# A top-32 selection on VectorE: its last marks of a group signal the group's end themselves, and its order counters are one pair per group of the loop's body

## The chip, the cores and the metric

The kernel runs on one core of one Trainium2 chip. The metric is the device time of one execution in microseconds (us); smaller is better.

## The reference, cut to what matters

The reference is one transformer layer on x of shape (2, 2048, 128): a modulated layer norm, a windowed nearest-neighbour attention, and a Fourier-mixed feed-forward part. The part that matters here is the choice of neighbours: for each row and each of 8 heads, the 32 nearest of the 64 preceding rows.

```python
query_sparse = relu(einsum('btd,nde->btne', x, enc_q))          # 8 heads of 16
k_windows = q_h[:, idx, :]                                      # the 64 rows before each row
dist = sqrt(((k_windows - q_h[:, :, None, :])**2 * m_h).sum(-1) + 1e-08)
neg_d, loc = top_k(-dist, 32)
infl = exp(-topd);  infl = infl / (infl.sum(-1, keepdims=True) + 1e-08)
context = einsum('btk,btkd->btd', infl, neighbor_v)
context = context + gate * 0.1 * (q_unit @ (hebb_U[h] @ hebb_V[h]))
outs.append(q_h * context)
...
x = x + ga * (stack(outs) @ decoder)
x = x + gb * ffn(layernorm(x) * (1 + cb) + sb)
```

## The kernel before

The 4096 rows are cut into 32 tiles of 128 (the code calls a tile's index i and its parity e). Each tile is handled in two groups, u = 0 and 1, so there are 64 groups, n = 2i + u. A group is a score array S of 128 partitions by 4 blocks (GB = 4) of 67 columns.

Five engines each run an instruction list of their own, with the order written out by hand in a function `body(i, e)` per engine. `run` unrolls the first two tiles, loops over the middle ones with two bodies per pass of the loop (14 passes), and unrolls the last ones. Engines wait for each other by semaphores only; a `wait_ge` holds back everything behind it on its engine.

For one group the work goes like this:

- GpSimd (POOL) spreads the queries (`expand`, tile A, L369); TensorE (PE) computes the scores into PSUM (`scores`, L944 to L950); ScalarE (ACT) copies them into S (`scores`, L499). That copy waits until the group two before it has been taken (`group_taken`).
- VectorE (DVE) finds the 32 largest of each row in `take8`: 4 rounds of 4 MAX8 (L828, 8 largest of a block into `first8` or `top8`) and 4 MATCH_REPLACE8 (L831, which replaces these 8 by a mark in R; each is preceded by a short MATCH_VALUE_LOAD). Each MAX8 raises `top8_found`, each replace raises `marked`, and VectorE waits for its own counters to keep the order. After round 0 it raises `first8_ready`.
- From `first8_ready` on, GpSimd subtracts (`distance`, tile Y, L377) and ScalarE takes the logarithm, the root and the exponential (L540, L546, L552).
- After the group's last round VectorE runs `end_group` (L835): it waits until all its marks are in, clears both counters after every second group (L840, L841), waits for the next group's scores and for the weights of the group before last (`group_ready`), and raises `group_taken` (L843).
- GpSimd's `weigh` (L389, tile W) waits for the exponential and for `group_taken` and multiplies Y by the marks R. TensorE transposes the result (`weights_t`, L989), ScalarE copies it (WT, L570), and TensorE forms denominators and contexts (L1002, L1010).

For every tile GpSimd also refines a reciprocal and forms the product O (L395 to L419); TensorE runs the decoder (L1028, L1030), the transposition of the second norm (L1036) and the feed-forward part (L1043 to L1045). For every second tile (e = 0) TensorE adds norms and values (L1020, L1021, L981), and one tile later GpSimd adds two products of the Hebbian term (L426, L429). All of this stands between the steps above, in a fixed order on each engine.

Of the kernel before, what the change touches and what calls it, by code (L numbers as in the profile page):

```python
# [29 lines left out]
GB = 4  # L30
# [6 lines left out]
PAIRS = B * T // P  # L37
# [6 lines left out]
ROUNDS = TOPK // 8  # L44
OUTSIDE = -2.0 ** 60
TAKEN = -2.0 ** 100
# [22 lines left out]
def build(nc, x, weights, consts, out):  # L69
    ctx = ExitStack()  # L70
    with ctx:
        def sb(name, shape, dt=F32):
            return ctx.enter_context(nc.sbuf_tensor(name, shape, dt))

        def sem(name):
            return ctx.enter_context(nc.semaphore(name))
# [5 lines left out]
        def co(name):  # L82
            a, w = CONST_COLS[name]
            return CO[:, a:a + w]

        def we(name):
            a, w = WEIGHT_COLS[name]
            return WE[:, a:a + w]
# [39 lines left out]
        R = sb("R", [P, 2, GB, SPAN])  # L128
# [91 lines left out]
        group_taken = sem("group_taken")  # L220
# [7 lines left out]
        v_copied = sem("v_copied")  # L228
        context_ready = sem("context_ready")

        top8_found = sem("top8_found")
        marked = sem("marked")

        den_summed = sem("den_summed")
        den_ready = sem("den_ready")
# [29 lines left out]
        def need(eng, s, value):  # L265

            if not isinstance(value, int) or value > 0:
                eng.wait_ge(s, value)  # L268

        def known(k, count):  # L270

            return not isinstance(k, int) or 0 <= k < count
# [71 lines left out]
        def _(pool):  # L344
# [35 lines left out]
            def weigh(n, e, u):  # L380

                if known(n, 2 * PAIRS):
                    need(pool, exp_ready, n + 1)
                    need(pool, group_taken, n + 1)
                    need(pool, wt_ready, n - 3)
                    w = W[:, e, u]
                    frame = bass.AP(tensor=w.tensor, offset=w.offset + e * RUN + u * ROWS,
                                    ap=[list(w.ap[0]), [P + STEP, GB], [1, SPAN]])
                    g.tensor_tensor(frame, Y[:, u], R[:, u], ALU.mult).then_inc(weights_ready, 1)  # L389
# [41 lines left out]
            def body(i, e):  # L431
                weigh(2 * i - 1, 1 - e, 1)
                expand(i + 1, 1 - e, 0)
                distance(2 * i, 0)
                expand(i + 1, 1 - e, 1)
                if isinstance(i, int) and i == 0:
                    for w in range(AHEAD, B * UNITS):
                        squares(w)
                if e == 1:
                    hebbian(i - 1)  # L440
                weigh(2 * i, e, 0)
                distance(2 * i + 1, 1)
                refined(i - 1)
                scaled(i - 1)
                gated(i - 1, 1 - e)
# [10 lines left out]
        def _(act):  # L456
# [38 lines left out]
            def scores(n, u):  # L495
                if known(n, 2 * PAIRS):
                    need(act, scores_ready, n + 1)
                    need(act, group_taken, n - 1)
                    a.activation(S[:, u], pS[u], ACT.Copy).then_inc(scores_copied, 1)  # L499

            def hidden(b):
# [185 lines left out]
        def _(dve):  # L687
            v = nc.vector
            steps = [0]

            def then(ins):

                steps[0] += 1
                ins.then_inc(dve_step, 1)
                dve.wait_ge(dve_step, steps[0])
# [20 lines left out]
            def signal(b):  # L716

                dve.wait_ge(q_ready, (b + 1) * UNITS)
                v.tensor_reduce(sig[:, 0, b:b + 1], qsum[:, b:b + 1], AX, ALU.add)
                then(v.tensor_reduce(sig[:, 1, b:b + 1],  # L720
                                     Q[:, b * TP:b * TP + T].rearrange("p (n e) -> p n e", e=8)[:, :, 7], AX, ALU.add))
                then(v.tensor_scalar(sig[:, 0, b:b + 1], sig[:, 0, b:b + 1], 1.0 / T, None, ALU.mult))
                v.scalar_tensor_tensor(sig[:, 2, b:b + 1], sig[:, 1, b:b + 1], 0.5 / (T // 8), sig[:, 0, b:b + 1],
                                       ALU.mult, ALU.add).then_inc(signal_ready, 1)

            def metric(b):

                dve.wait_ge(softplus_ready, b + 1)
                then(v.scalar_tensor_tensor(met[:, 4, b:b + 1], met[:, 0, b:b + 1], 0.0, met[:, 3, b:b + 1],
                                            ALU.max, ALU.add))  # L730
                v.tensor_scalar(HM2[:, b], co("head"), met[:, 4, b:b + 1], 2.0, ALU.mult,
                                ALU.mult).then_inc(metric_ready, 1)
                dve.wait_ge(q2_ready, b * UNITS + 1)
                key_norms(b, 0, UNIT)

            def key_norms(b, start, end):
                part = slice(b * TP + start, b * TP + end)
                v.tensor_scalar(QM2[:, part], Q2[:, part], met[:, 4, b:b + 1], None,  # L738
                                ALU.mult).then_inc(key_norms_ready, 1)

            def other_key_norms(b):
                dve.wait_ge(padded, 3 * (b + 1))
                key_norms(b, UNIT, TP)
# [24 lines left out]
            for b in range(B):  # L768
                last = v.tensor_copy(silu_rows[:, b], silu_c[:, 3, b:b + 1].to_broadcast([P, P]))
            last.then_inc(silu_ready, 1)  # L770
            moments1(0)
            for w in range(B * UNITS):
# [6 lines left out]
                if w == 0:  # L779
# [3 lines left out]
                    for j, add in ((0, 0.0), (1, 1.0), (3, 0.0), (4, 1.0)):  # L783
                        last = v.tensor_scalar(mod[:, j], pm[:, j], add, None, ALU.add)
# [14 lines left out]
            def fold():  # L799

                for b in range(B):
                    v.tensor_tensor(DEC[:, b], we("decoder"), gates[:, 0, b], ALU.mult)
                    v.tensor_tensor(FB[:, b], we("bias"), gates[:, 1, b], ALU.mult)
                dve.wait_ge(ff_product, 2)
                for b in range(B):
                    v.tensor_tensor(FF[:, b], bank[5][:, 0:D], gates[:, 1, b], ALU.mult)
                dve.wait_ge(heb_product, 1)
                v.tensor_tensor(HEB[:], bank[5][:, D:D + HD].rearrange("p (h d) -> p h d", h=1).to_broadcast([P, NH, HD]),
                                co("head").rearrange("p (h d) -> p h d", d=1).to_broadcast([P, NH, HD]),
                                ALU.mult).then_inc(setup_done, 1)  # L810

            def group_ready(n):


                if known(n, 2 * PAIRS):
                    need(dve, scores_copied, n + 1)
                    need(dve, weights_ready, n - 1)

            def take8(r, u):


                src = R if r else S
                found = top8 if r else first8[:, u]
                before = u * GB * ROUNDS
                for k in range(GB):
                    if r:
                        dve.wait_ge(marked, before + GB * (r - 1) + k + 1)
                    v.max(found[:, k], src[:, u, k]).then_inc(top8_found, 1)  # L828
                for k in range(GB):
                    dve.wait_ge(top8_found, before + GB * r + k + 1)  # L830
                    v.match_replace(R[:, u, k], found[:, k], src[:, u, k], TAKEN).then_inc(marked, 1)  # L831
                if r == 0:
                    dve.sem_inc(first8_ready)

            def end_group(n, u):  # L835

                if known(n, 2 * PAIRS):
                    dve.wait_ge(marked, (u + 1) * GB * ROUNDS)
                    if u:
                        dve.sem_clear(marked)  # L840
                        dve.sem_clear(top8_found)  # L841
                    group_ready(n + 1)
                    dve.sem_inc(group_taken)  # L843

            def body(i, e):
                n = 2 * i
                more = known(i, PAIRS)
                if isinstance(i, int) and i == 0:
                    group_ready(n)
                end_group(n - 1, 1)  # L850
                if more:
                    take8(0, 0)
                    take8(1, 0)
                if isinstance(i, int) and i == 1:
                    metric(1)
                    other_key_norms(1)
                if more:
                    take8(2, 0)
                if isinstance(i, int) and i == 0:
                    fold()  # L860
                if more:
                    take8(3, 0)
                if isinstance(i, int) and i == 0:
                    signal(1)
                end_group(n, 0)
                if more:
                    take8(0, 1)
                    take8(1, 1)
                    take8(2, 1)
                    take8(3, 1)  # L870

            run(dve, body)

        @block.tensor
# [258 lines left out]
```

## Time and profile before

| what | value |
|---|---|
| median of 3 runs | 426.51 us (425.6 to 426.72) |
| the profiled execution | 426.44 us |
| its span, first to last instruction | 424.6 us |
| mean granted TensorE clock | 0.851 |
| VectorE busy | 373.7 us, 88% of the span |
| TensorE, ScalarE, GpSimd busy | 76%, 68%, 64% |

The profiled execution is 0.07 us from the median, so its span and the 1.84 us around it can be used for sums against either. Busy time does not count waits, branches and semaphore instructions, which an engine's sequencer handles; rows of the sequencer carry a q (DVEq). The granted clock is a share of TensorE's full 2.4 GHz; half of it is 1.2 GHz.

### The profile page before, as it was taken

The numbers are of one execution on the slowest core, as the hardware profiler recorded it, in microseconds if no ns is written. First come the engines' busy times: TensorE is split into PE (matmuls) and PEld (weight loads), VectorE is DVE, ScalarE is ACT, GpSimd is POOL, SyncE is SP. The second block draws the span as 40 slices with busy tenths as digits, with TensorE's granted clock in tenths as the row PEclk, the third lists the DMA queues.
The fourth block names the chain that finished last, engine by engine and source line by source line (L and its number), as shares of the span: only waits on it lengthen the run. The fifth ranks groups of instructions, "written<-read, shape, count | busy, mean of one in ns | idle before, by whom it ended". The sixth has DMA issues, their size and how long they took to land.

```text
span 424.6 us, 19244 instructions
## 1 busy us (share of the span) xinstructions
PE 320.9 (76%) x6074; PEld 223.9 (53%) x6074; DVE 373.7 (88%) x3209; ACT 290.5 (68%) x969; POOL 272.7 (64%) x437
## 2 busy tenths in 40 slices
PE   3858767777776879688877878887879787787764
PEld 2524544555554546465655546554656465554653
DVE  4996999999999999999999999999999999999930
ACT  2583755867777756767787767776776778676753
POOL 2253486766778674867776766868495877676541
PEclk9986686979899987968899878898896989987865
DMA  8302110202020200102020202020110202020000
GB/s 265 77 5 74 44 38 3 86 7 83 6 83 6 83 6 30 60 0 83 6 83 6 83 6 83 6 83 6 52 37 10 79 0 90 0 83 8 10 6 14
DMA packets 20947, 19.07 MB, mean 45 GB/s; under 512 B 1984, under 2 KB 20544, under 8 KB 20928
## 3 DMA queue, kind: packets, MB, share of 16 engines
q1 hardware_dynamic: 20352, 17.31, 12.0%
q10 hardware_dynamic: 576, 1.52, 1.0%
q8 instruction: 10, 0.16, 0.2%
q14 instruction: 9, 0.07, 0.1%
HBM read 3.62 MB, written 2.10 MB: 13 GB/s over the span
## 4 chain that ended last, share of the span: by engine, by line
DVE 80%; PE 7%; issue 5%; DMA 3%; ACT 2%; DVEq 2%; POOL 0%; SPq 0%; POOLq 0%
DVE R L831 45%; DVE top L828 22%; DVE first L828 9%; DMA X<-x 2%; PE bank L965 2%; PE bank L909 1%; DVEq L268 1%; DVE QM L738 1%; DVE XN L712 1%; PE bank L1043 1%; PE bank L989 1%; DVEq L843 1%; PE bank L1002 0%; DMA KN<-QM 0%; ACT WT L570 0%
## 5 line engine op out<-in xcount | busy, mean ns | idle before, releaser
L831 DVE MATCH_REPLACE8 R<-top,R 128x67 f32<-128x67 f32 x768 | 154.5, 213 | 0.0
L828 DVE MAX8 top<-R 128x8 f32<-128x67 f32 x768 | 117.1, 215 | 0.0
L389 POOL TENSOR_TENSOR W<-Y,R 128x268 f32<-128x268 f32 x64 | 48.3, 754 | 88.2 <-DVEq L843 44.8
L369 POOL TENSOR_TENSOR A<-Q,HM 128x512 f32 (+1 forms) x64 | 69.5, 1086 | 10.6 <-PE bank L950 6.9
L989 PE MATMUL bank<-CO,W 128*128 128x128 f32 x256 | 42.9, 293 | 38.4 <-POOL W L389 38.4
L828 DVE MAX8 first<-S 128x8 f32<-128x67 f32 x256 | 39.6, 217 | 25.9 <-DVE R L831 23.4
L499 ACT ACTIVATE S<-bank 128x268 f32<-128x268 f32 x64 | 25.0, 390 | 54.2 <-PE bank L950 35.4
L831 DVE MATCH_VALUE_LOAD R<-top,R 128x8 f32 x768 | 60.8, 79 | 0.0
L944 PE MATMUL bank<-KN,CO 128*32 128x268 f32 x512 | 51.0, 477 | 4.3 <-DMA KN<-QM 4.1
L989 PEld LDWEIGHTS bank<-CO,W 128*128 128x128 f32 x256 | 30.3, 148 | 44.5 <-issue 37.1
L831 DVE MATCH_REPLACE8 R<-first,S 128x67 f32<-128x67 f32 x256 | 51.5, 213 | 0.0
L950 PE MATMUL bank<-KQ,A 128*32 128x67 f32 x2048 | 47.1, 238 | 0.0
L1002 PE MATMUL bank<-WT,CO 128*32 128x128 f32 x512 | 28.9, 363 | 23.6 <-ACT WT L570 23.6
L570 ACT ACTIVATE WT<-bank 128x512 f32<-128x512 f32 x64 | 38.3, 599 | 8.8 <-PE bank L989 7.4
L377 POOL TENSOR_TENSOR Y<-first,S 128x268 f32<-128x268 f32 x64 | 41.2, 643 | 0.1
L950 PEld LDWEIGHTS bank<-KQ,A 128*32 128x32 f32 x2048 | 35.9, 118 | 9.3 <-issue 2.6
L1002 PEld LDWEIGHTS bank<-WT,CO 128*32 128x32 f32 x512 | 16.2, 138 | 32.6 <-ACT WT L570 32.0
L1010 PEld LDWEIGHTS bank<-WT,V 128*32 128x32 f32 x2048 | 31.9, 140 | 0.6
L1010 PE MATMUL bank<-WT,V 128*32 128x32 f32 x2048 | 30.8, 226 | 0.0
L540 ACT ACTIVATE Y<-Y 128x268 f32<-128x268 f32 x64 | 27.2, 426 | 3.3 <-POOL Y L377 0.7
L552 ACT ACTIVATE Y<-Y 128x268 f32<-128x268 f32 x64 | 26.8, 419 | 1.1
L546 ACT ACTIVATE Y<-Y 128x268 f32<-128x268 f32 x64 | 27.0, 421 | 0.6
(126 smaller groups left out, 679.0 us busy)
## 6 DMA issues: line engine op xcount, KB each, us to landing
KQ<-Q SPq DMA_DIRECT2D x32, 160.0 KB, 2.0
KN<-QM SPq DMA_DIRECT2D x32, 160.0 KB, 2.1
HV<-HT SPq DMA_DIRECT2D x16, 160.0 KB, 2.1
X<-x SPq DMA_DIRECT2D x8, 256.0 KB, 7.8
out<-OUT SPq DMA_DIRECT2D x32, 64.0 KB, 1.6
CO<-consts ACTq DMA_DIRECT2D x1, 537.5 KB, 7.0
WE<-weights ACTq DMA_DIRECT2D x1, 449.0 KB, 4.6
WE<-weights ACTq DMA_DIRECT2D x1, 433.5 KB, 7.8
```

The source lines that it names most:

```text
L369: g.tensor_tensor(A[:, u].rearrange("p s k (h t) -> p (s k) h t", t=ROWS), q, m.to_broadcast([P, RUNS, NH, ROWS]), ALU.mult).then_inc(expa ...
L377: g.tensor_tensor(Y[:, u], first8[:, u, :, 0:1].to_broadcast([P, GB, SPAN]), S[:, u], ALU.subtract).then_inc(dist2_ready, 1)
L389: g.tensor_tensor(frame, Y[:, u], R[:, u], ALU.mult).then_inc(weights_ready, 1)
L540: a.activation(Y[:, u], Y[:, u], ACT.Ln, bias=1e-8).then_inc(chain, 1)
L570: a.activation(WT[:, :, u].rearrange("p k g h t -> p k (g h t)"), pW[u], ACT.Copy, scale=1.0 / TAKEN).then_inc(wt_copied, 1)
L828: v.max(found[:, k], src[:, u, k]).then_inc(top8_found, 1)
L831: v.match_replace(R[:, u, k], found[:, k], src[:, u, k], TAKEN).then_inc(marked, 1)
L944: t.matmul(pS[u][g * SROWS:(g + 1) * SROWS], co("minus_head"), spans, start=True, stop=False)
L950: last = t.matmul(pS[u][g * SROWS:(g + 1) * SROWS, k], A[:, u, g, k], KQ[:, e, start:start + SPAN], start=False, stop=(k == GB - 1))
L989: last = t.transpose(pW[u][:, k], W[:, e, u, k], ident)
L1002: last = t.matmul(pD[a * PQ:(a + 1) * PQ, :], ones[:, s, :], by_segment[:, :, :, 2 * a + s, :], start=(s == 0), stop=(s == 1))
L1010: last = t.matmul(pC[a * PQ:(a + 1) * PQ, g * PQ:(g + 1) * PQ], V[:, g, s, a * PQ:(a + 1) * PQ], rows[:, :, g, 2 * a + s, :], start=(s == ...
```

## The change

VectorE's functions are rewritten. `end_group` goes: the four replaces of the last round raise `group_taken` themselves, so that a group counts 4 in it, and the waits on it in GpSimd's `weigh` and ScalarE's `scores` are scaled to match. The two order counters become four pairs, one for each group of the loop's body (slot 2e + u). A new `retire` waits for the previous group's counters to be full and clears them; it is called in round 1 of the next group, between that round's MAX8 and its replaces. `group_ready` stays ahead of each group and now ends with an increment of a new semaphore that nobody waits for.

```diff
-        top8_found = sem("top8_found")
-        marked = sem("marked")
+        top8_found = [sem(f"top8_found{k}") for k in range(4)]
+        marked = [sem(f"marked{k}") for k in range(4)]
+        group_begun = sem("group_begun")
...
-                    need(pool, group_taken, n + 1)
+                    need(pool, group_taken, GB * n + GB)
...
-                    need(act, group_taken, n - 1)
+                    need(act, group_taken, GB * n - GB)
...
             def group_ready(n):
                 if known(n, 2 * PAIRS):
                     need(dve, scores_copied, n + 1)
                     need(dve, weights_ready, n - 1)
+                    dve.sem_inc(group_begun)
+            def retire(n, slot):
+                if known(n, 2 * PAIRS):
+                    dve.wait_ge(marked[slot], GB * (ROUNDS - 1))
+                    dve.sem_clear(marked[slot])
+                    dve.wait_ge(top8_found[slot], GB * ROUNDS)
+                    dve.sem_clear(top8_found[slot])
-            def take8(r, u):
+            def take8(r, u, slot, last=None):
...
                 for k in range(GB):
                     if r:
-                        dve.wait_ge(marked, before + GB * (r - 1) + k + 1)
-                    v.max(found[:, k], src[:, u, k]).then_inc(top8_found, 1)
+                        dve.wait_ge(marked[slot], GB * (r - 1) + k + 1)
+                    v.max(found[:, k], src[:, u, k]).then_inc(top8_found[slot], 1)
+                if last is not None:
+                    retire(last, (slot - 1) % 4)
                 for k in range(GB):
-                    dve.wait_ge(top8_found, before + GB * r + k + 1)
-                    v.match_replace(R[:, u, k], found[:, k], src[:, u, k], TAKEN).then_inc(marked, 1)
+                    dve.wait_ge(top8_found[slot], GB * r + k + 1)
+                    v.match_replace(R[:, u, k], found[:, k], src[:, u, k],
+                                    TAKEN).then_inc(group_taken if r == ROUNDS - 1 else marked[slot], 1)
...
-            def end_group(n, u):
-                if known(n, 2 * PAIRS):
-                    dve.wait_ge(marked, (u + 1) * GB * ROUNDS)
-                    if u:
-                        dve.sem_clear(marked)
-                        dve.sem_clear(top8_found)
-                    group_ready(n + 1)
-                    dve.sem_inc(group_taken)
...
+                for u in range(2):
+                    if known(i, PAIRS):
+                        group_ready(n + u)
+                        take8(0, u, 2 * e + u)
+                        take8(1, u, 2 * e + u, n + u - 1)
```

The one-time steps of the first tiles (`metric`, `other_key_norms`, `fold`, `signal`) keep their places between the same rounds.

## Rows read from the trace of the kernel before

**Rows 1.** The page: busy time by engine; the chain that ended last, by engine.
```profile
PE 320.9 (76%) x6074; PEld 223.9 (53%) x6074; DVE 373.7 (88%) x3209; ACT 290.5 (68%) x969; POOL 272.7 (64%) x437
...
DVE 80%; PE 7%; issue 5%; DMA 3%; ACT 2%; DVEq 2%; POOL 0%; SPq 0%; POOLq 0%
```
**Rows 2.** Waits over the span: who for whom, total us, times, longest us.
```profile
POOL W L389 <- DVEq L843: 44.8, 32, 2.2
...
DVE first L828 <- DVE R L831: 23.4, 62, 0.5
```
**Rows 3.** Timeline of VectorE, two group boundaries: start us, us, instruction, idle before.
```profile
151.13 0.62 DVE L828 MAX8 first<-S 128x8 f32<-128x67 f32 x4 [0.26 <-DVE R L831]
...
152.32 0.21 DVE L831 MATCH_REPLACE8 R<-first,S 128x67 f32<-128x67 f32 x1
152.45 0.61 DVE L828 MAX8 top<-R 128x8 f32<-128x67 f32 x4
152.97 0.07 DVE L831 MATCH_VALUE_LOAD R<-top,R 128x8 f32 x1
...
156.24 0.21 DVE L831 MATCH_REPLACE8 R<-top,R 128x67 f32<-128x67 f32 x1
156.97 0.62 DVE L828 MAX8 first<-S 128x8 f32<-128x67 f32 x4 [0.51 <-DVE R L831]
```
**Rows 4.** The chain through the second boundary: start us, us, piece.
```profile
156.58 0.05 DVEq L841
...
156.66 0.06 DVEq L268
...
156.88 0.09 issue
```
**Rows 5.** VectorE's sequencer: duration ns, first and last start us, in two windows.
```profile
L833 DVEq EVENT_SEMAPHORE  x1: 21/21/21, 151.8 to 151.8; - x1
...
L287 DVEq MOVE  x1: 36/36/36, 156.1 to 156.1; - x1
```
**Rows 6.** Timeline of GpSimd: weighings of groups 3, 11, 15, 18, 19, 21, 23, 27, 63.
```profile
65.72 0.75 POOL L389 TENSOR_TENSOR W<-Y,R 128x268 f32<-128x268 f32 x1 [1.55 <-DVEq L843]
...
111.41 0.75 POOL L389 TENSOR_TENSOR W<-Y,R 128x268 f32<-128x268 f32 x1
...
134.25 0.75 POOL L389 TENSOR_TENSOR W<-Y,R 128x268 f32<-128x268 f32 x1 [1.04 <-DVEq L843]
...
151.26 0.76 POOL L389 TENSOR_TENSOR W<-Y,R 128x268 f32<-128x268 f32 x1 [0.69 <-DVEq L843]
...
157.10 0.75 POOL L389 TENSOR_TENSOR W<-Y,R 128x268 f32<-128x268 f32 x1 [1.22 <-DVEq L843]
...
170.32 0.75 POOL L389 TENSOR_TENSOR W<-Y,R 128x268 f32<-128x268 f32 x1 [2.82 <-ACT Y L552]
...
179.95 0.75 POOL L389 TENSOR_TENSOR W<-Y,R 128x268 f32<-128x268 f32 x1 [0.16 <-DVEq L843]
...
203.26 0.75 POOL L389 TENSOR_TENSOR W<-Y,R 128x268 f32<-128x268 f32 x1 [0.19 <-ACT Y L552]
...
408.25 0.75 POOL L389 TENSOR_TENSOR W<-Y,R 128x268 f32<-128x268 f32 x1 [1.64 <-ACT Y L552]
```
**Rows 7.** Timeline of TensorE: two transpositions of weights (groups 19 and 20).
```profile
157.98 1.11 PE L989 MATMUL bank<-CO,W 128*128 128x128 f32 x4 [1.47 <-POOL W L389]
...
167.12 0.60 PE L989 MATMUL bank<-CO,W 128*128 128x128 f32 x4
```
**Rows 8.** Stretches of e = 0 tiles: length, busy us by engine, granted clock, DMA.
```profile
65.57:76.99 11.42, 9.69 (x173) 6.93 (x177) 10.64 (x96) 7.85 (x29) 7.39 (x12) 0.70 0.02 4
...
111.27:122.70 11.43, 9.83 (x193) 7.22 (x194) 10.65 (x97) 8.50 (x31) 7.44 (x13) 0.85 0.04 14
134.12:145.54 11.42, 9.07 (x193) 6.58 (x193) 10.64 (x96) 9.29 (x32) 7.39 (x12) 1.00 0.10 37
...
385.29:396.47 11.18, 9.65 (x157) 7.04 (x157) 10.64 (x97) 7.48 (x27) 7.41 (x12) 0.69 0.04 10
```

More of the change, by code:

```diff
@@ L823, in take8 @@
                 found = top8 if r else first8[:, u]
-                before = u * GB * ROUNDS
                 for k in range(GB):
                     if r:
-                        dve.wait_ge(marked, before + GB * (r - 1) + k + 1)
-                    v.max(found[:, k], src[:, u, k]).then_inc(top8_found, 1)
+                        dve.wait_ge(marked[slot], GB * (r - 1) + k + 1)
+                    v.max(found[:, k], src[:, u, k]).then_inc(top8_found[slot], 1)
+                if last is not None:
+                    retire(last, (slot - 1) % 4)
@@ L845, in body @@
             def body(i, e):
                 n = 2 * i
[L847 to L870, printed above, removed]
+                for u in range(2):
[3 more added lines that the diff above has]
+                        take8(1, u, 2 * e + u, n + u - 1)
+                    if isinstance(i, int) and i == 1 and u == 0:
+                        metric(1)
+                        other_key_norms(1)
+                    if known(i, PAIRS):
+                        take8(2, u, 2 * e + u)
+                    if isinstance(i, int) and i == 0 and u == 0:
+                        fold()
+                    if known(i, PAIRS):
+                        take8(3, u, 2 * e + u)
+                    if isinstance(i, int) and i == 0 and u == 0:
+                        signal(1)
```

## The prediction, made before the changed kernel was run

> **What bounds the kernel now.** The page comes first. VectorE is busy 88% of the span, and the chain that ended last runs over it for 80%; no other engine passes 76% [rows 1]. That reads as a VectorE-bound kernel, and the waits seem to agree: the first MAX8 of a group stood idle 62 times, 23.4 us together, and each time what ended the wait was VectorE's own replace before it [rows 2]. The timeline shows the two kinds of gap: 0.26 us ahead of an odd group, 0.51 us where counters are also cleared [rows 3].
>
> A chain that ended last names one path, though, and does not say how close the second is. So the next view was the waits of GpSimd's weighing, where VectorE's result goes back into the other engines. It waited for `group_taken` 32 times of 64 [rows 2]; in the others something else came last. In order of time [rows 6] there is a pattern of four groups, one pass of the loop. The weighing of group 19 begins at 157.10. TensorE transposes its result at 157.98 and comes to that of group 20 only at 167.12, without waiting for it: in those 9.14 us it is paced by its own list (contexts, scores, feed-forward, norms, values) [rows 7]. The exponential of group 21 queues behind that on ScalarE, so weighing 21 waits for ScalarE and begins at 170.32. From there GpSimd works off its list almost without a break until weighing 23 at 179.95, where it waited for VectorE for 0.16 us and no more. From 19 to 23 took 22.85 us; without VectorE it would have taken 22.69. That second chain passes through no step of VectorE, and it is nearly as long as VectorE's own four groups.
>
> How long it is depends on TensorE's granted clock in the e = 0 tile. The stretches shown have 0.70, 0.85 and 1.00 of 2.4 GHz [rows 8], that is, it stood at 1.2 GHz for part of the first two. Of 15 such stretches, the first and last shown, 8 have 0.69 or 0.70, 4 have 0.85 and 3 have 1.00. The chain measured from weighing to weighing, less the waits for VectorE in it [rows 6]: clock 0.70, 19 to 23, 22.69 us, and 23 to 27, 23.31 us with none; 0.85, 11 to 15, 22.84 - 1.04 = 21.80; 1.00, 15 to 19, 22.85 - 0.69 - 1.22 = 20.94 at most.
>
> **The change, part by part.** *The wait for the group's last marks and the clears at its end go.* Nothing of that work is put elsewhere on the path, except the clears, below. Gone are 23.4 us of gaps [rows 2], and also the overlap that the gaps cost: inside a group a MAX8 starts 0.13 us after the last replace started, while that replace lasts 0.21 [rows 3], so 0.08 us more for each of 62 boundaries, 5.0 us. Together 28.4 us on VectorE, 0.46 per group.
>
> *`group_ready` stays at the boundary.* Its register operations, its waits and the increment of `group_begun` stand where the old ones stood, 0.31 us from 156.66 to the MAX8 at 156.97 [rows 3, 4]. I cost it at nothing, because the sequencer runs ahead of the engine: the increment after round 0 was made at 151.80 [rows 5], 0.05 us after that round's last MAX8 ended (151.13 + 0.62), while its last replace began only at 152.32 [rows 3]. So there are about 0.5 us of cover for 0.31. If the cover were gone it would cost 0.31 + 0.08 a group. At the loop's branch it is thin: the branch's last register move ends at 156.14 [rows 5], 0.31 more is 156.45, and the engine could begin at 156.24 + 0.13 = 156.37 [rows 3]. That is 0.08 us, 14 times, 1.1 us.
>
> *`retire`, two waits and two clears between the MAX8 and the replaces of round 1, 63 times.* The last mark of round 0 is in at 152.53 and seen 0.05 later. A clear with its pause takes 0.08 (156.58 to 156.66) [rows 4], two take 0.16, and 0.09 passes until the engine starts [rows 4]: 152.83, against 152.97 at which the first replace of the round is loaded anyway [rows 3]. There is 0.14 us to spare, so I take nothing. What waits behind the retire is that replace, and behind it the whole group. The trace shows no clear while the engine is busy; bounds: nothing, and, if a clear holds until the engine is empty, 153.06 (152.45 + 0.61) + 0.05 + 0.16 + 0.09 = 153.36, which is 0.39 us late per group. I take the lower end, since increment and branch of the same sequencer were not held [rows 5].
>
> On this the Trainium skill has a rule that speaks against the change (Perfetto Trace Analysis, "Identifying Dependency Chains"): an instruction with several conditions may have EventSemaphore instructions put ahead of it. Such an instruction took 0.02 us here [rows 5]; with two of them and their pauses in the retire the spare 0.14 us is about used up, and the sum would stay.
>
> *`group_taken` from the replaces.* Weighing and copy see it 0.17 to 0.43 us sooner after the last replace, by the boundary's sequencer steps (0.26 - 0.09; 156.88 less 156.24 + 0.21) [rows 3, 4]. The scaled thresholds may add a register operation to GpSimd's and ScalarE's lists; one of VectorE's lasts 0.06 [rows 4], at most 3 weighings x 15 x 0.06 = 2.7 us if bare, nothing if done ahead, which I take, as at the boundary.
>
> *VectorE alone*, then: 28.4 - 1.1 = 27.3 us, or 426.44 - 27.3 = 399.1 us. Its four groups would take 2 x 11.42 [rows 8] - 2 x (0.26 + 0.51) - 4 x 0.08 + 0.08 = 21.1 us.
>
> **Where the gain goes.** A pass can't be shorter than the second chain. From weighing 3 (65.72) to weighing 63 (408.25) there are 15 passes, 342.53 us, 22.84 each [rows 6]. With the same mix of clocks a pass saves 22.84 - 22.69 = 0.15 us eight times, 1.04 us four times, and at full clock, where VectorE's 21.1 is the longer, 1.74 us three times: 1.2 + 4.2 + 5.2 = 10.6 us. Ahead of weighing 3 three boundaries shrink, 3 x 0.46 = 1.4 us, and that weighing has 1.55 us of waiting to give. Behind weighing 63 nothing changes: it waited for ScalarE, not for VectorE [rows 6]. In all 12.0 us, **414.4 us**. The rest of VectorE's 27 us comes back as a new wait: its first MAX8 for ScalarE's copy of the scores, some 15 us.
>
> Its own bounds: with half of the low-clock passes at 23.31 the sum is 9.5 us (416.9); if every pass were a low-clock one it is 15 x 0.15 + 1.4 = 3.7 (422.7); if none were, 27.3 (399.1). The mix can shift, as shorter passes put TensorE's waits elsewhere. I expect it to stay about as it is, since the waits ahead of the slow stretches (for O, for W, for WT) belong to the second chain.
>
> **The rivals.**
> - *VectorE stays the bound*, 399.1 us (398 to 407). It needs TensorE at full clock in nearly all e = 0 tiles. For it: TensorE would wait less. Against it: 12 of 15 have a low stretch now, and weighing 23 had 0.16 us to give. 15%.
> - *The clears hold until the engine is empty*, 0.39 us a group: four groups take 22.66, the saving is 15 x 0.18 + 1.4 = 4.1 us, 422.3 us. 5%.
> - *Slower: the retire's waits and clears are four separate steps behind an empty engine.* In place of 0.39 it is 0.39 + two more steps of 0.02 [rows 5] to 0.06, each with a pause of 0.03 [rows 4], 0.49 to 0.57 us a group, between MAX8 and replace of round 1. Four groups then take 23.06 to 23.38, 0.22 to 0.54 more than now, and 15 passes of that make 430 to 435 us. It decides from (22.84 - 21.1) / 4 = 0.435 us a group on. Against it: the run-ahead of the sequencer [rows 5]. 6%.
> - *The change doesn't do what it says*: the first MAX8 of a group still starts only when the last replace is through and the boundary's steps follow one another, so the gaps stay, 425.5 to 427.5 us. Against it: the MAX8 of a next round starts before the replace's end. 6%. In the Trainium skill (VectorE: DVE Perf Modes, "The DRAIN you can't avoid") a following instruction can't issue until the pipe is empty, and a semaphore between instructions costs nothing extra; by that rule this rival holds. The trace disagrees: gaps of 0.26 and 0.51 us where it waits for its own semaphore, and a start 0.08 us ahead of the end where that wait was long met.
>
> **How the numbers follow.** The forecast has 68%, within 408 to 421 us. A measurement of this kernel can tell about 0.3%, 1.3 us, from no change. Faster: the forecast, VectorE as the bound, and held clears, 88%; same 6%; slower 6%. The range runs from VectorE's own bound, 399, to every pass at low clock, 423; it leaves out the two last rivals and the edges of the others, under 20%.
>
> **What would show it.** Right: the gaps of 0.26 and 0.51 are gone between groups that wait for nothing; the first MAX8 waits for ScalarE's S instead, some 15 us; VectorE's busy time stays near 374 us; the weighings of groups 7, 11, 15 and so on hardly wait for VectorE, and their distances are 21 to 23 us, by the clock. The retire's place: the first replace of round 1 starts 0.13 us after that round's last MAX8 starts. Wrong: idle time ahead of that replace (held clears); gaps of 0.2 us or more at every boundary (run-ahead missing); or no waits of VectorE at all, with passes of 21.1 us (then the second chain was shorter than I read it, or the clock rose).

## The result, and the profile after

The changed kernel took 407.15 us, median of 4 runs (405.58 to 408.9), beside 426.62 us for the kernel before (4 runs, 425.6 to 427.33). The ratio is 0.9546, 95% interval 0.9524 to 0.9568: 19.5 us less, where the forecast was 12.0 less. The time lies between the band given with the forecast (408 to 421) and the rival in which VectorE stays the bound (398 to 407), so it alone does not say which of the two holds; the experiments do. The profiled execution took 407.19 us with a span of 405.3, against 426.44 and 424.6.

The page after, against [rows 1]: busy time by engine, and the chain that ended last, by engine.

```profile
PE 309.4 (76%) x6074; PEld 215.5 (53%) x6074; DVE 368.9 (91%) x3209; ACT 289.7 (71%) x969; POOL 272.4 (67%) x437
...
PE 38%; ACT 21%; POOL 17%; issue 13%; DVE 4%; DMA 3%; POOLq 2%; SPq 0%; ACTq 0%
```

VectorE is busier than ever as a share, 91%, and has all but left the chain that ended last: 80% before, 4% now. That chain now runs over TensorE, ScalarE and GpSimd. A high busy share alone would have named the wrong engine.

The waits after, against [rows 2] (who for whom, total us, times, longest):

```profile
POOL W L390 <- ACT Y L553: 59.1, 37, 6.3
...
DVE first L836 <- ACT S L500: 8.8, 10, 2.7
POOL W L390 <- DVE R L841: 8.3, 3, 4.1
```

The 62 waits of the first MAX8 for VectorE's own replace (23.4 us) are gone; instead it waits 10 times for ScalarE's S. The weighing waits for the exponential. One of the three waits in the last row is the weighing of group 21 at 162.93; the last mark of that group was in at 158.27 (158.07 + 0.20, below), so there the row names the wrong engine, and the exponential is what is left.

VectorE's timeline at two boundaries, against [rows 3]:

```profile
152.84 0.20 DVE L841 MATCH_REPLACE8 R<-top,R 128x67 f32<-128x67 f32 x1
152.97 0.60 DVE L836 MAX8 first<-S 128x8 f32<-128x67 f32 x4
...
154.15 0.20 DVE L841 MATCH_REPLACE8 R<-first,S 128x67 f32<-128x67 f32 x1
154.28 0.60 DVE L836 MAX8 top<-R 128x8 f32<-128x67 f32 x4
154.80 0.06 DVE L841 MATCH_VALUE_LOAD R<-top,R 128x8 f32 x1
...
158.07 0.20 DVE L841 MATCH_REPLACE8 R<-top,R 128x67 f32<-128x67 f32 x1
158.20 0.60 DVE L836 MAX8 first<-S 128x8 f32<-128x67 f32 x4
```

At both boundaries the MAX8 starts 0.13 us after the last replace started, as inside a group; 0.26 and 0.51 us of idle time are gone, and the overlap of 0.07 us is back. The sequencer at the first of them, against [rows 5] (duration in ns, first and last start):

```profile
L818 DVEq EVENT_SEMAPHORE  x1: 50/50/50, 152.4 to 152.4; - x1
...
L826 DVEq EVENT_SEMAPHORE_RANGE_CLEAR  x1: 54/54/54, 154.5 to 154.5; - x1
```

L818 is the increment of `group_begun`: made at 152.4, about 0.5 us before the MAX8 that it precedes in the program. L826 is the second clear of the retire. It starts at 154.5, to a tenth, and takes 0.05, so with 0.09 for the engine's start the replaces could have begun at about 154.65; the first of the round is loaded at 154.80. The lines of the retire's two waits (L823, L825) have no row of their own.

The passes, from weighing to weighing. First GpSimd's weighings of groups 3, 19, 21, 23, 27 and 63, against [rows 6]:

```profile
64.05 0.75 POOL L390 TENSOR_TENSOR W<-Y,R 128x268 f32<-128x268 f32 x1
...
150.96 0.76 POOL L390 TENSOR_TENSOR W<-Y,R 128x268 f32<-128x268 f32 x1
...
162.93 0.75 POOL L390 TENSOR_TENSOR W<-Y,R 128x268 f32<-128x268 f32 x1 [2.69 <-DVE R L841]
...
172.80 0.75 POOL L390 TENSOR_TENSOR W<-Y,R 128x268 f32<-128x268 f32 x1 [0.40 <-ACT Y L553]
...
194.78 0.75 POOL L390 TENSOR_TENSOR W<-Y,R 128x268 f32<-128x268 f32 x1
...
388.47 0.75 POOL L390 TENSOR_TENSOR W<-Y,R 128x268 f32<-128x268 f32 x1
```

From weighing 3 to 63 it is 324.42 us, before 342.53: 18.1 of the 19.3 us by which the span shrank. Of these the last pass alone gave 3.6 (22.92 to 19.36). The start gave 1.67 (64.05 against 65.72), and behind weighing 63 it is 0.48 longer (16.83 against 16.35).

A pass cut in two halves at its second weighing, so the first half of the pass from 19 to 23 is 19 to 21. Windows of the first halves, before: length, busy us by engine, granted clock, DMA; one row of each clock and the sum over all 15.

```profile
111.41:123.73 12.32, 10.31 (x195) 7.52 (x195) 11.54 (x106) 9.36 (x33) 7.40 (x12) 0.86 0.09 33
134.25:145.68 11.43, 9.07 (x193) 6.58 (x193) 10.65 (x97) 9.29 (x33) 7.39 (x13) 1.00 0.11 42
157.10:170.32 13.22, 11.11 (x193) 7.98 (x193) 12.44 (x114) 9.32 (x33) 7.39 (x12) 0.74 0.08 31
...
sum 189.61, PE 158.53 PEld 114.40 DVE 178.18 ACT 140.46 POOL 110.94; mean PE 10.57 PEld 7.63 DVE 11.88 ACT 9.36 POOL 7.40
```

The same after:

```profile
129.00:141.34 12.34, 10.29 (x195) 7.30 (x194) 12.34 (x113) 9.53 (x34) 7.38 (x12) 0.86 0.10 36
...
194.78:206.21 11.43, 9.29 (x195) 6.80 (x195) 11.43 (x106) 9.08 (x33) 7.40 (x13) 1.00 0.11 39
215.83:229.19 13.36, 11.64 (x195) 8.31 (x195) 12.46 (x115) 9.25 (x33) 7.38 (x12) 0.74 0.09 34
...
sum 178.26, PE 146.11 PEld 105.77 DVE 177.35 ACT 139.34 POOL 111.01; mean PE 9.74 PEld 7.05 DVE 11.82 ACT 9.29 POOL 7.40
```

At each clock a first half is as long after as before: 13.2 and 13.4 us at 0.74, 12.4 and 12.3 at 0.86, 11.4 and 11.4 at 1.00. What changed is how many there are of each: 8, 4 and 3 before, 1, 6 and 8 after. With the lengths of before, the mix after gives 13.23 + 6 x 12.38 + 8 x 11.43 = 178.95, against 178.26 measured. So 10.7 of the 11.35 us that the first halves gave go with the mix of clocks. The second halves gave 6.76 us (152.92 to 146.16), of which the last one, with the shorter list behind the last groups, 1.68 (9.81 to 8.13). In them a low clock has become more frequent, 8 of 15 below 1.00 where it was 6. One of each, before and after:

```profile
170.32:179.95 9.63, 6.84 (x180) 4.65 (x180) 8.86 (x81) 7.20 (x26) 8.78 (x14) 1.00 0.16 56
162.93:172.80 9.87, 8.26 (x181) 5.52 (x181) 8.54 (x78) 7.20 (x26) 8.79 (x15) 0.83 0.15 51
```

So the stretches at low clock moved as well as grew rarer: no pass before was free of them, and 13 of 15 after still hold one.

### The profile page after: what moved, and what is told of

It reads as the page before. It is cut to its first block, busy times and chain, and to the rows that moved or that the text cites. A ratio compares the mean times of both kernels' runs of the same rounds, so it can differ in the third digit from the quotient of the medians.

```text
span 405.3 us, 19262 instructions
## 1 busy us (share of the span) xinstructions
PE 309.4 (76%) x6074; PEld 215.5 (53%) x6074; DVE 368.9 (91%) x3209; ACT 289.7 (71%) x969; POOL 272.4 (67%) x437
## 4 chain that ended last, share of the span: by engine, by line
PE 38%; ACT 21%; POOL 17%; issue 13%; DVE 4%; DMA 3%; POOLq 2%; SPq 0%; ACTq 0%
PE bank L937 6%; ACT WT L571 5%; PE bank L943 5%; POOL W L390 4%; POOL A L370 3%; PE bank L995 3%; POOL Y L378 3%; PE bank L1003 3%; PE bank L1036 3%; PE bank L982 3%; PE bank L1029 2%; ACT Y L553 2%; DMA X<-x 2%; PE bank L958 2%; ACT Y L547 2%
## 5 line engine op out<-in xcount | busy, mean ns | idle before, releaser
L390 POOL TENSOR_TENSOR W<-Y,R 128x268 f32<-128x268 f32 x64 | 48.5, 758 | 68.1 <-ACT Y L553 59.1
L370 POOL TENSOR_TENSOR A<-Q,HM 128x512 f32 (+1 forms) x64 | 69.4, 1085 | 10.7 <-PE bank L943 7.0
L982 PE MATMUL bank<-CO,W 128*128 128x128 f32 x256 | 41.7, 287 | 32.7 <-POOL W L390 32.5
L937 PE MATMUL bank<-KN,CO 128*32 128x268 f32 x512 | 50.0, 468 | 4.9 <-DMA KN<-QM 4.6
L500 ACT ACTIVATE S<-bank 128x268 f32<-128x268 f32 x64 | 24.9, 389 | 38.4 <-PE bank L943 33.3
L982 PEld LDWEIGHTS bank<-CO,W 128*128 128x128 f32 x256 | 29.4, 145 | 38.8 <-issue 34.5
L995 PE MATMUL bank<-WT,CO 128*32 128x128 f32 x512 | 25.8, 331 | 24.7 <-ACT WT L571 24.7
L995 PEld LDWEIGHTS bank<-WT,CO 128*32 128x32 f32 x512 | 14.6, 126 | 33.1 <-ACT WT L571 32.8
L1003 PEld LDWEIGHTS bank<-WT,V 128*32 128x32 f32 x2048 | 30.1, 133 | 0.3
L1003 PE MATMUL bank<-WT,V 128*32 128x32 f32 x2048 | 29.5, 219 | 0.0
```

What stands on the lines that cost most here:

```text
L370: g.tensor_tensor(A[:, u].rearrange("p s k (h t) -> p (s k) h t", t=ROWS), q, m.to_broadcast([P, RUNS, NH, ROWS]), ALU.mult).then_inc(expa ...
L937: t.matmul(pS[u][g * SROWS:(g + 1) * SROWS], co("minus_head"), spans, start=True, stop=False)
L982: last = t.transpose(pW[u][:, k], W[:, e, u, k], ident)
L995: last = t.matmul(pD[a * PQ:(a + 1) * PQ, :], ones[:, s, :], by_segment[:, :, :, 2 * a + s, :], start=(s == 0), stop=(s == 1))
L1003: last = t.matmul(pC[a * PQ:(a + 1) * PQ, g * PQ:(g + 1) * PQ], V[:, g, s, a * PQ:(a + 1) * PQ], rows[:, :, g, 2 * a + s, :], start=(s == ...
```

## The experiments

Two theories stood against each other. A: the time after is the second chain's (weighing, TensorE's list, exponential, weighing), and its length goes with the clock. B: VectorE still sets it, with less at the boundary. Ratios are to the kernel before.

**One round less for VectorE**, in the changed kernel and in the one before.

```diff
-ROUNDS = TOPK // 8
+ROUNDS = TOPK // 8 - 1
...
-                        take8(3, u, 2 * e + u)
```

> This kernel is the changed one with VectorE's fourth round left out (it keeps the 24 nearest rows, not 32), so VectorE has 1.31 us less work in each of 64 groups, 84 us in all, and every other engine the same. If the second chain (GpSimd, TensorE, ScalarE) sets the pass after the change, the time falls only by the start, the passes that VectorE bounded and the tail: 395 to 405 us, and VectorE waits for ScalarE's S or GpSimd's W in nearly every group. If VectorE still sets it, a pass is 4 x 3.92 = 15.7 us and the time is 320 to 335 us.

> The kernel before with VectorE's fourth round left out (24 nearest rows, not 32). Second chain: the old boundary no longer matters, the time is within 4 us of the changed kernel with three rounds, 395 to 408 us, though VectorE was 88% busy and on 80% of the chain that ended last. VectorE as the only bound: 84 us less than before, 340 to 345 us.

Measured: 404.54 us (402.82 to 406.26), ratio 0.9501 (0.9453 to 0.955), and 402.91 (399.94 to 405.88), ratio 0.9463 (0.9381 to 0.9545). The waits of the first:

```profile
POOL W L390 <- ACT Y L553: 62.4, 37, 4.6
DVE first L836 <- ACT S L500: 60.2, 31, 3.2
...
DVE first L836 <- POOL W L390: 28.3, 15, 2.6
```

VectorE's busy time fell from 368.9 to 288.1 us, and 81 us less work bought 2.6 us, which is inside the spread of the runs; the rest turned into waits for S and for W. From weighing 3 to 63 it bought nothing, 325.55 us beside 324.42:

```profile
sum 325.55, PE 260.36 PEld 183.21 DVE 238.01 ACT 248.47 POOL 240.63; mean PE 17.36 PEld 12.21 DVE 15.87 ACT 16.56 POOL 16.04
```

So the second chain is there, in both kernels: with VectorE out of the way they take the same time within their spreads. In the changed kernel it sets nearly all of the time; theory B falls. The kernel before with one round less also tells something of the clock. It keeps the old boundary and the old signals, yet its first halves, cut in the same way, have 1 at low clock, 4 in the middle and 10 at full. So the other mix doesn't need the new signals: it comes also where VectorE merely has less to do.

**The wait for the last marks, put back alone**, ahead of the increment in `group_ready`; the clears stay in the retire.

```diff
                     need(dve, weights_ready, n - 1)
+                    need(dve, group_taken, GB * n)
                     dve.sem_inc(group_begun)
```

> The changed kernel with one wait put back: ahead of each group VectorE waits until all earlier groups are taken, that is, for its own last replaces. The clears stay inside round 1. If the wait for the last marks was what cost the time, each boundary costs 0.26 + 0.08 us again, a pass of VectorE is 21.1 + 1.4 = 22.4 us or a little more, and the time is 417 to 424 us. If the clears' leaving the boundary was what gained, it stays within 2 us of 407.

Measured: 413.34 us (412.25 to 414.94), ratio 0.9713 (0.9683 to 0.9743), between the two expectations and in neither. VectorE at a boundary:

```profile
152.82 0.21 DVE L842 MATCH_REPLACE8 R<-top,R 128x67 f32<-128x67 f32 x1
153.18 0.62 DVE L837 MAX8 first<-S 128x8 f32<-128x67 f32 x4
```

and its share of the chain:

```profile
DVE 84%; PE 7%; issue 3%; DMA 3%; ACT 1%; DVEq 0%; SPq 0%; POOL 0%; another core or an unknown queue 0%
```

Without the wait this MAX8 would start 0.13 us after the replace, at 152.95; it starts at 153.18. At 56 of 62 boundaries it is 0.35 to 0.38 us. The wait costs 0.23 us a group, not the 0.34 expected; behind it stands only the increment, where the old boundary had register steps too. Even so VectorE sets the end again. Of the 19.5 us, 6.2 hang on the wait (413.34 against 407.15). The other 13.3 come with the steps behind the old wait and the clears, which this run doesn't part: with VectorE as the bound in both kernels a pass takes 21.92 us here and took 22.84 before, 0.92 less in each of 15.

**The clears back at the boundary**, the retire called ahead of round 0.

```diff
+                        retire(n + u - 1, (2 * e + u - 1) % 4)
                         take8(0, u, 2 * e + u)
-                        take8(1, u, 2 * e + u, n + u - 1)
+                        take8(1, u, 2 * e + u)
```

> The changed kernel with the two waits and two clears moved from round 1 back to the group's boundary, behind group_ready. No wait for the last marks. If the sequencer's run-ahead of about 0.5 us covers what stands there, 0.31 + 0.16 = 0.47 us fits, the boundary stays without a gap except at the loop's branch (0.1 to 0.25 us, 14 times) and the time is 406 to 410 us. If clears hold until the engine is empty, each boundary costs 0.3 us or more and it is 415 us or more.

Measured: 408.24 us (407.02 to 408.98), ratio 0.9579 (0.956 to 0.9597), 1.1 above the changed kernel with intervals that overlap, as expected. The second chain sets the time here too, so what VectorE loses at a boundary has to be read from the trace. At 38 of 62 boundaries the MAX8 starts 0.12 or 0.13 us after the last replace, as inside a group: without a wait for the group's last mark the clears and their waits cost nothing there. Of the 13 boundaries with the loop's branch, 8 have 0.39 to 0.43, the gap that was expected, and the others more:

```profile
148.26 0.23 DVE L841 MATCH_REPLACE8 R<-top,R 128x67 f32<-128x67 f32 x1
148.66 0.62 DVE L836 MAX8 first<-S 128x8 f32<-128x67 f32 x4 [0.17 <-DVE top L836]
```

**The Hebbian step ahead of a weighing** on GpSimd, to shorten its stretch of the second chain: in the changed kernel, in the one before, and with one round less.

```diff
+                if e == 1:
+                    hebbian(i - 1)
...
-                if e == 1:
-                    hebbian(i - 1)
```

> The changed kernel with GpSimd's two Hebbian products (L426, L429 of the kernel before, 1.5 us) moved in every second tile from between the weighings of groups 4k+1 and 4k+2 to ahead of weighing 4k+1, where GpSimd waits 2.2 to 4 us for ScalarE's exponential. Second chain: GpSimd's unbroken stretch from weighing 4k+1 to 4k+3 falls from 9.5 to about 8 us, the chain by up to 1.2 us a pass, until VectorE's 21.1 us bounds: 396 to 402 us. If VectorE or TensorE alone set the pass of the changed kernel: 406 to 409 us, no change against it.

> The same move in the kernel before, where VectorE's 22.8 us a pass bound and the second chain had 0 to 2 us of slack. Expected 424 to 426.5 us: next to nothing, since VectorE's four groups and their boundaries stay. If the gain of the move is independent of VectorE it is 418 or less.

> The changed kernel with the Hebbian products early and without VectorE's fourth round (24 nearest rows, not 32), so that the second chain stands alone. If GpSimd's stretch is in that chain, the pass falls by about 1 to 1.2 us against the three-round kernel without the move: 386 to 392 us. If the chain runs through TensorE and ScalarE only, it stays at 402 to 405.

Measured: 405.88 us (404.85 to 407.2), ratio 0.9521 (0.9488 to 0.9554); 426.91 (425.77 to 427.95), ratio 1.0018 (1.0001 to 1.0036); 398.95 (398.56 to 399.35), ratio 0.9367 (0.9336 to 0.9397). The first missed: 1.3 us, within the spread, in place of 5 or more. In the kernel before the move bought nothing, as expected (0.4 us above the range given). The waits of the first show why it missed:

```profile
POOL W L390 <- ACT Y L553: 38.5, 38, 2.4
POOL QI L427 <- ACT IQ L598: 24.5, 16, 5.2
```

What the weighing saves of its wait for the exponential (59.1 to 38.5), the moved step spends on a new wait for ScalarE's IQ. The third fell between its two expectations, 5.6 us below the run with one round less, so the place of that step counts for something once VectorE is out of the way, but it isn't what the chain hangs on.

**TensorE kept at work while it waits**: four matmuls into an unused part of a bank ahead of its wait for WT, four ahead of its wait for O, for each tile; nothing reads them. The wait for `den_ready` moves ahead of the first four.

```diff
-                    need(pe, wt_copied, 2 * i + 2)
                     need(pe, den_ready, i)
+                    for _ in range(4):
+                        t.matmul(bank[5][:, 3 * P:4 * P], ident, co("same_head"), start=True, stop=True)
+                    need(pe, wt_copied, 2 * i + 2)
...
                     need(pe, out_ready, k)
+                    for _ in range(4):
+                        t.matmul(bank[7][:, 3 * P:4 * P], ident, co("same_head"), start=True, stop=True)
```

> The changed kernel with 4 additional matmuls of constants, their results unused, at two places where TensorE waits: ahead of the denominators (for WT, 0.7 to 1.0 us) and ahead of the decoder (for O, 0.9 us). They cost nothing at full clock if they fit the waits. If the granted clock in the e = 0 tiles decides how long the second chain is, and TensorE's waits go before its fall, the clock rises towards 1.00, the passes of 21.9 to 24.4 us become 21.1, and the time is 396 to 402 us. If the clock does not matter or does not rise: 407 to 412 us.

Measured: **394.61 us** (394.45 to 394.64), ratio 0.9265 (0.9243 to 0.9286), better than expected and the fastest of all versions that do the whole work. The pass from weighing 19 on:

```profile
147.24:168.27 21.03, 19.62 (x407) 15.11 (x406) 21.03 (x194) 16.46 (x57) 16.16 (x26) 1.00 0.13 45
```

The clock is 1.00 in all 15 passes, the length 21.03 (the first is 21.21, the last two 20.86 and 19.88), and VectorE is busy for all of it. It waits once:

```profile
DVE first L836 <- ACT S L500: 2.2, 1, 2.2
```

Now VectorE is the bound, at what the prediction had worked out for its four groups, 21.1. The 256 added matmuls (512 rows in the trace, two for each) cost nothing that can be seen, though TensorE is busy for 33 us more.

The same eight in the kernel before, the four ahead of WT alone in the changed one, all eight with one round less, and all eight with the Hebbian step moved:

> The kernel before with the same 8 additional matmuls. There VectorE's 22.8 us a pass set the time at any clock, so a higher clock shortens only the start and the end: 422 to 426 us. If the clock alone made the gain of the additional matmuls, independent of VectorE's boundary, it is 413 to 415 us.

> The changed kernel with only the 4 additional matmuls ahead of the denominators, where TensorE waits for ScalarE's WT. If that wait, in the middle of the stretch after which the clock falls, is enough to keep the clock, the time is 395 to 398 us; if the wait for O counts as much, some falls stay and it is 399 to 404; if neither place matters for the clock it is 407 or more.

> The changed kernel with the 8 additional matmuls and without VectorE's fourth round (24 nearest rows, not 32): the second chain alone, at full clock. From the kernel before I read 20.9 us a pass for it at clock 1.00, so it should be just under VectorE's 21.0 and the time 388 to 394 us, far from the 84 us that VectorE has less to do.

> The changed kernel with the 8 additional matmuls and with GpSimd's Hebbian products early. With the clock at 1.00 VectorE's four groups (21.0 us) already set the pass, so shortening GpSimd's part of the second chain gives nothing more: 393.5 to 395.5 us, as without it. If GpSimd's part still counted: 391 or less.

Measured: in the kernel before 425.38 us (423.77 to 429.07, 10 runs), ratio 1.0005 (0.9974 to 1.0037), nothing; WT alone 396.71 (396.64 to 402.53), ratio 0.9353 (0.928 to 0.9425), as its first expectation has it, with one of four runs at 402.53; one round less 392.79 (392.09 to 393.49), ratio 0.9216 (0.9189 to 0.9243), as expected; with the step moved 396.97 (396.89 to 396.99), ratio 0.9314 (0.9298 to 0.9329), a miss: it is 2.4 above the eight alone. Its passes are not longer (314.62 us from weighing 3 to 63, 314.34 without the move), as expected. 2.26 of the 2.4 us lie ahead of weighing 3 (65.19 against 62.93), where the moved step waits 5.2 us for IQ the first time. A pass of the kernel before with the eight, and its boundary wait:

```profile
156.75:179.60 22.85, 19.71 (x406) 15.14 (x406) 21.30 (x193) 16.66 (x58) 16.20 (x27) 1.00 0.12 42
```

```profile
DVE first L828 <- DVE R L831: 23.4, 62, 0.5
```

Two passes with WT alone, one at full clock and one with a fall:

```profile
211.59:232.60 21.01, 17.84 (x390) 13.32 (x390) 21.01 (x193) 16.44 (x57) 16.16 (x26) 1.00 0.13 45
232.60:254.35 21.75, 19.53 (x392) 14.98 (x392) 21.09 (x194) 16.23 (x57) 16.20 (x26) 0.92 0.12 44
```

And a pass with the eight and one round less:

```profile
166.89:187.96 21.07, 19.63 (x407) 15.11 (x406) 16.08 (x146) 16.50 (x57) 16.20 (x26) 1.00 0.13 45
```

The last row is the second chain by itself at full clock: 21.07, with VectorE busy for only 16.08 of it. VectorE's own pass is 21.03, so at full clock the two are equal. In the kernel before, VectorE with its boundaries needs 22.85, and a full clock buys nothing there. Alone the change is worth 19.5 us and the filled waits nothing that can be told; together they are worth 32 us (426.24 to 394.61).

## Why the prediction was right, and where it was off

- **What bounds the kernel**: right. VectorE filled 88% of the span, and a second chain stood close behind it, read as 0.15 to 1.74 us a pass by its clock. The runs with one round less show that chain. They also put it further off than the forecast's mean of 0.7 us a pass: 325.55 us for the 15 passes in the changed kernel is 1.1 a pass less than 342.53, with the mix of clocks that it has then.
- **VectorE's gain at the boundary**: right. Gaps and lost overlap are gone [rows 3]. The 0.08 us at the loop's branch are there too: with TensorE at full clock 13 of 62 boundaries have 0.18 to 0.22 us from replace to MAX8, the others 0.12 or 0.13. VectorE by itself was put at 399.1 us; with TensorE at full clock it makes 394.6. Its pass was right (21.1, measured 21.03), and start, last pass and tail came out shorter: weighing 3 at 62.93, the last pass 19.88, and 15.3 us behind weighing 63.
- **The run-ahead of `group_ready`**: right, about 0.5 us of cover, as read from [rows 5]. When the increment was made at 152.4, five of VectorE's instructions ahead of its MAX8 had not yet begun (152.45 to 152.84). The Trainium skill (TensorE: Matmul & The Clock Gate, "Architectural detail: the array is 16× 32×32, not 1× 128×128") puts VectorE's queue at 8 instructions; the trace agrees so far as 5 is less than 8. The fallback price, 0.31 + 0.08 if the cover were gone, was too high for the wait put back alone: 0.23 a group.
- **The retire at no cost**: right, with about 0.15 us to spare for the predicted 0.14, and without the added semaphore instructions that were weighed. The rival of held clears falls with it, and so does the one in which four steps make it slower.
- **The rival that the change does nothing**: fell. A MAX8 starts 0.13 us after the start of a replace that takes 0.20, and a wait on VectorE's own result costs 0.23 us a group. The rule of the Trainium skill weighed there (VectorE: DVE Perf Modes, "The DRAIN you can't avoid") has an exception that the prediction left out: by the same section a following instruction that is not held starts earlier. The trace agrees with the exception, and for these instructions with neither half of the rule as the prediction gave it.
- **What the passes save**: the term that was mis-sized. It was put at 10.6 us, with the mix of clocks "about as it is"; it measured 18.1. The lengths by clock were about right, the mix was not: in the first halves low, middle and full went from 8, 4 and 3 to 1, 6 and 8, which is worth 10.7 us there. With this mix the prediction's own 0.15, 1.04 and 1.74 us a pass would have made 20.3; it came to 18.1. The one low pass took 24.41 us. The six full ones with a low clock in their second half took 21.15 to 21.51 and not 21.1, the middle ones 21.73 to 22.26 and not 21.80. The last pass, at 1.00 and with its shorter list, gave 3.6. The reason given, that the waits ahead of the slow stretches belong to the second chain, was no reason for the clock to stay. Filling TensorE's waits shows that the falls come with them: with the wait for WT filled, 11 of 15 passes have no fall, with that for O filled too, all. The mix moved the same way in two other runs with shorter passes: in the run with the wait put back, whose pass is only 0.9 us shorter than before, 2 of 15 first halves had the low clock, and in the kernel before with one round less 1. By which of TensorE's waits this comes about stays open. Its wait for W shrank (38.4 to 32.5 us), which may be the link and is not shown.
- **The start**: 1.4, measured 1.67. **"Behind weighing 63 nothing changes"**: 0.48 us longer.
- **What comes back as a wait**: the first MAX8 does wait for S, for 8.8 us and not some 15, as more of VectorE's gain reached the end. VectorE's busy time was said to stay near 374; it is 368.9, as it had to be by the prediction's own 5.0 us of overlap.

## What to carry to other kernels

A chain that ended last over one engine doesn't say how close the next is: take work away from that engine in one run, and see how much of it comes back as waits. When a step is removed on the bound engine, the second chain's length is what is left, and if it depends on TensorE's clock, neither assume that the clock stays nor that it rises; carry both ends. Once two chains are nearly equal, look for edits that are worth nothing alone: filling TensorE's waits gave nothing before this change and 12.5 us behind it.

## What the runs showed of the hardware

- VectorE's sequencer made an increment about 0.5 us ahead of the instruction behind it (152.4, MAX8 at 152.97), and clears while the engine was at work (154.4 and 154.5, in a MAX8 from 154.28 to 154.88); two clears with their waits lay hidden behind one round of MAX8. At the loop's branch the cover was short: 0.05 to 0.09 us late, and about 0.3 with the clears there.
- A wait of VectorE for its own last result costs 0.23 us, of which 0.15 is idle time and 0.08 lost overlap.
- A few matmuls in the places where TensorE waited kept its granted clock at 1.00, the 2.4 GHz level, in every pass of the changed kernel (0.97 over the whole span, 0.885 without them). The Trainium skill (TensorE: Matmul & The Clock Gate, "HAM oscillation — how this bites in real kernels") tells of a loop whose waits bring the throttle back in each of its tiles; the falls here agree, as they came in 13 of 15 passes and went when the waits were filled.
- The spread of the runs went with the clock: 4 runs of the changed kernel lie within 3.3 us, 4 with the clock held within 0.2 us. In the kernel before, where the same matmuls did not hold the clock in every pass, 10 runs lie within 5.3 us, the three longest at the lowest mean clock (0.937).
